# The order of TensorE's work in each step: H and the output projection ahead of the attention products

## Chip, cores and metric

The kernel runs on the eight cores of one Trainium2 chip. Each core takes an eighth of the batch and none waits for another. The time is that of the slowest core, in microseconds (us) of device time, and the median of several executions is given.

## What is computed

The input x has 1024 images of 64 rows (C), 14 positions (SEQ) and 64 channels (EMB). It is normalised in groups of two channels over each image, attention over the 14 positions follows in each row, and x is added. Cut to what matters:

```python
x_n = (g - mean(g)) / sqrt(var(g) + 1e-5)            # per image, groups of 2 channels
q, k, v = x_n @ Wq.T + bq, x_n @ Wk.T + bk, x_n @ Wv.T + bv
energy = einsum('bcqd,bckd->bcqk', q, k)
energy1 = einsum('al,bclv->bcav', w_c, energy)       # mixed over positions
energy1 = layernorm(energy1) * ln_g + ln_b           # over the last axis
att = softmax(energy1 / sqrt(EMB))
out = x + einsum('bcal,bclv->bcav', att, v)
```

## The kernel before

A core has 128 images and works on them in 64 pairs; two images lie on the 128 partitions as two sets of 64 channels. Two pairs make a unit, and the softmax part runs once a unit on both pairs. All arithmetic is in float32.

The code is written for each engine by itself. Every engine walks through the same numbered steps (`for q in STEPS`, from -5 to 72), issues its instructions in the order in which they stand there, and waits on semaphores. No scheduler moves anything. Step q handles several pairs, each at another stage:

- **H** (L678, `h_columns`), for pair q+1: TensorE multiplies the scaled product of Wq and Wk with x into `ps_h`. ScalarE turns `ps_h` into `hbd` (L386, `h_out`, two instructions), with bias and scale.
- **E** (L696, `energies`), for pair q: 32 small matmuls of `hbd` with x into `ps_e`; ScalarE copies it out as `en` (L376). TensorE executes each float32 matmul as two instructions, so E has 64 in the trace.
- **Mixing** (L662), in even steps for the unit of pairs q-2 and q-1: w_c times `en` into `ps_m`. VectorE then takes the sums `esum` (L514) and the centred values `cent` (L520), ScalarE the squares `sq` (L422), and VectorE, ScalarE and GpSimd make the layer norm and softmax (`lrs`, `t`, `tmax`, `ex`, `den`, `att`). VectorE transposes `att`, and eight DMAs bring it to `att_bd`.
- **Attention products** (Z, L635, `attended`), for pair q-8 (`Z_LAG`): 32 small matmuls of x's rows with `att_bd` into `ps_z`, 64 in the trace. ScalarE copies `ps_z` to `zt` (L395, `z_out`).
- **Output projection** (O, L684, `outputs`), for pair q-9 (`O_LAG`): Wv, scaled, times `zt` into `ps_o`. VectorE adds bias and x (L554, `result`), and a DMA stores the pair.
- Statistics for the group norm: VectorE's `bn_stats`, then two small matmuls in odd steps (`group_means`, L647 and L648), VectorE's `gneg` to `gvar`, GpSimd's `gscale` and `gshift` (L306), and in even steps two small matmuls for the biases (`bias_products`, L654 and L655).

What sets the order around the change: `wait_for_h(q + 1)` waits until `hbd` of pair q is written, which also says that `ps_h` is free. `wait_for_outputs(q - 9)` waits for `zt` and the scaled Wv of pair q-9 and for the result of pair q-10. `attended(q - 8)` waits for `att_bd`, for x's rows and for `zt` of pair q-9. H and O are issued in turn, eight matmuls in all, so both wait behind the waits of both. ScalarE's queue in step q is, in this order:

```python
energies_out(q - 1); first_rsqrt(u)      # the latter in odd steps
z_out(q - Z_LAG)
exponential(u - 1)                       # even steps
scaled_a(q + 2); scaled_v(q - Z_LAG)
squares(u)                               # even steps
h_out(q + 1)
mean_square(q + STATS_LEAD)
```

`z_out` waits for the last attention product of its step, and `h_out` for the last H matmul. Both Z and H are present in steps 8 to 62: 28 even ones and 27 odd ones. Steps before 8 have no Z, those after 62 no H.

Of the kernel before, what the change touches and what calls it, by code (L numbers as in the profile page):

```python
# [31 lines left out]
Z_LAG = 8  # L32
# [9 lines left out]
def conv_preact_kernel(nc, x_t, x_rows, consts, out_t, SEQ, EMB):  # L42
# [4 lines left out]


    NP, _, COLS = x_t.shape
    ROWS = PAIR * SEQ  # L50
    DATA = 2 * ROWS
# [11 lines left out]
    with ExitStack() as ctx:  # L63
# [137 lines left out]
        def after(eng, semaphore, value):  # L201
            if value > 0:
                eng.wait_ge(semaphore, value)

        def has(q):
            return 0 <= q < NP

        def unit(u):
            return 0 <= u < NU

        def fills(q, slots=X_SLOTS):
            return (q // slots + 1) * DMA

        def moves(u):
            return (u // BD_SLOTS + 1) * MOVES * DMA
# [7 lines left out]
        def batch(b):  # L223
            return slice(EMB * b, EMB * b + EMB)

        def other(b):
            return batch(SETS - 1 - b)
# [388 lines left out]
        def _(pe):  # L616
# [9 lines left out]
            def attended(q):  # L626
                u = q // UNIT
                pe.wait_ge(att_moved[u % BD_SLOTS], moves(u))
                pe.wait_ge(xs_loaded[q % XS_SLOTS], fills(q, XS_SLOTS))
                after(pe, zt_ready, q)  # L630
                for i in range(BLOCKS):
                    for c in range(2):
                        for b in range(SETS):
                            rows = slice(FOUR * c, FOUR * (c + 1))
                            z = nc.tensor.matmul(ps_z[other(b), c, i * DATA:(i + 1) * DATA],  # L635
                                                 xs[rows, q % XS_SLOTS, b, i],
                                                 att_bd[rows, u % BD_SLOTS, b, :, q % UNIT, i, 0:ROWS],
                                                 start=True, stop=True)
                z.then_inc(z_mm, 1)

            def group_means(q):
                m = q // GN_PAIRS % 2
                pe.wait_ge(square_ready, q + GN_PAIRS)
                after(pe, gvar_ready, groups(q - GN_PAIRS))
                after(pe, o_bias_ready, groups(q - GN_PAIRS))
                after(pe, cent_ready, q // UNIT - 2)
                nc.tensor.matmul(group_moments[:, OWN], part["group"], moments[:, m], start=True, stop=True)  # L647
                nc.tensor.matmul(group_moments[:, OTHER], part["group_other"], moments[:, m], start=True,  # L648
                                 stop=True).then_inc(gm_mm, 1)

            def bias_products(q):
                k = q % B_SLOTS
                pe.wait_ge(gshift_ready, groups(q))
                nc.tensor.matmul(h_sums, a_bd[:], gshift[:, k:k + GN_PAIRS], start=True, stop=True)  # L654
                nc.tensor.matmul(o_sums, part["wv_bd"], gshift[:, k:k + GN_PAIRS], start=True,  # L655
                                 stop=True).then_inc(bias_mm, 1)

            def mixing(u):
                pe.wait_ge(en_ready, UNIT * (u + 1))
                after(pe, cent_ready, u)  # L660
                for s in range(PAIR):
                    m = nc.tensor.matmul(mixed, part[f"mix{s}"],  # L662
                                         en[:, u % 2, :, :, :, s].rearrange("p j u i k -> p (j u i) k"),
                                         start=s == 0, stop=s == PAIR - 1)
                m.then_inc(mix_mm, 1)

            def wait_for_h(q):
                pe.wait_ge(a_wts_ready, q + 1)
                pe.wait_ge(xt_loaded[q % X_SLOTS], fills(q))
                after(pe, hbd_ready, SETS * q)  # L670

            def wait_for_outputs(q):
                pe.wait_ge(v_wts_ready, q + 1)
                pe.wait_ge(zt_ready, q + 1)
                after(pe, res_ready, 2 * q)

            def h_columns(q, b, j):
                h = nc.tensor.matmul(ps_h[batch(b), j, 0:HALF], a_wts[batch(b), q % W_SLOTS],  # L678
                                     columns(q, HALF * j, HALF)[batch(b)], start=True, stop=True)
                if j == SIDES - 1:  # L680
                    h.then_inc(h_mm, 1)

            def outputs(q, b, c):
                o = nc.tensor.matmul(ps_o[batch(b), c, 0:HALF], v_wts[other(b), q % W_SLOTS],  # L684
                                     zt[other(b), q % 2, c], start=True, stop=True)
                if c == 1:
                    o.then_inc(o_mm, 1)

            def energies(q):
                pe.wait_ge(hbd_ready, SETS * (q + 1))  # L690
                after(pe, en_ready, q)
                for j in range(2):
                    for i in range(BLOCKS):
                        for c in range(2):
                            g, m = 2 * i + c, BLOCKS * j + i
                            e = nc.tensor.matmul(ps_e[FOUR * c:FOUR * c + TALL, m * ROWS:(m + 1) * ROWS],  # L696
                                                 hbd[:, q % 2, 2 * g + j].rearrange("p b w -> p (b w)")[:, 0:TALL],
                                                 columns(q, g * DATA + j * ROWS, ROWS), start=True, stop=True)
                e.then_inc(e_mm, 1)

            for q in STEPS:
                u = q // UNIT - 1
                if has(q - Z_LAG):
                    attended(q - Z_LAG)
                if has(q + 1):
                    wait_for_h(q + 1)
                if has(q - O_LAG):
                    wait_for_outputs(q - O_LAG)
                for j in range(SIDES):
                    for b in range(SETS):  # L710
                        if has(q + 1):
                            h_columns(q + 1, b, j)
                        if has(q - O_LAG):
                            outputs(q - O_LAG, b, j)
                if q % UNIT == 1 and has(q + 3):
                    group_means(q + 3)
                if q % UNIT == 0 and has(q + 2):
                    bias_products(q + 2)
                if q % UNIT == 0 and unit(u):
                    mixing(u)  # L720
                if has(q):
                    energies(q)
# [84 lines left out]
```

## Time and profile before

| | |
|---|---|
| median of three runs | 543.57 us (540.82 to 545.29) |
| the profiled execution | 539.31 us |
| its slowest core, core 6 | span 537.4 us, mean granted clock 0.932 |
| spans of the other cores | 514.4 to 536.9 us |
| TensorE busy, matmuls and weight loads | 83% and 56% of the span |
| VectorE, ScalarE, GpSimd busy | 59%, 62%, 53% |

The profile follows the slowest core. The span is the time from the first to the last instruction; the execution's own time is 1.9 us longer. No engine is busy all the time, so waits between engines set the length of a step, and they are read from the order of time within a pair of steps.

### The profile page before, as it was taken

The numbers are of one execution on the slowest core, as the hardware profiler recorded it, in microseconds if no ns is written. First come the engines' busy times: TensorE is split into PE (matmuls) and PEld (weight loads), VectorE is DVE, ScalarE is ACT, GpSimd is POOL, SyncE is SP. The second block draws the span as 40 slices with busy tenths as digits, with TensorE's granted clock in tenths as the row PEclk, the third lists the DMA queues.
The fourth block names the chain that finished last, engine by engine and source line by source line (L and its number), as shares of the span: only waits on it lengthen the run. The fifth ranks groups of instructions, "written<-read, shape, count | busy, mean of one in ns | idle before, by whom it ended". The sixth has DMA issues, their size and how long they took to land.

```text
span 537.4 us, 22873 instructions; the slowest of 8 cores (514.4 to 537.4 us)
## 1 busy us (share of the span) xinstructions
PE 444.6 (83%) x9608; PEld 300.8 (56%) x9608; DVE 317.7 (59%) x712; ACT 332.3 (62%) x609; POOL 283.0 (53%) x428
## 2 busy tenths in 40 slices
PE   1798889887887988879879889888888988788665
PEld 1364547664665565646656656656665666555432
DVE  7322443774776476747756756767775777455542
ACT  1445544777677575757776767767765777765221
POOL 4414444665665364656664664656655666655510
PEclk9995676998999898999999989999998999999699
DMA  8960013388787668496886697788787666656675
GB/s 228 327 215 1 2 41 113 114 252 253 218 257 243 211 185 285 155 265 228 239 274 199 183 288 221 211 257 255 230 303 205 223 224 193 183 177 193 190 210 208
DMA packets 40181, 111.00 MB, mean 207 GB/s; under 512 B 7184, under 2 KB 7184, under 8 KB 40080
## 3 DMA queue, kind: packets, MB, share of 16 engines
q1 hardware_dynamic: 39936, 109.08, 64.9%
q8 instruction: 76, 1.25, 1.0%
q10 hardware_dynamic: 144, 0.47, 0.4%
q14 instruction: 25, 0.20, 0.1%
HBM read 63.39 MB, written 29.36 MB: 173 GB/s over the span
## 4 chain that ended last, share of the span: by engine, by line
PE 48%; POOL 21%; issue 18%; DVE 4%; ACT 2%; SPq 1%; DMA 1%; POOLq 1%; DVEq 0%; ACTq 0%
PE ps_h L678 13%; PE ps_e L696 11%; PE ps_m L662 10%; PE ps_z L635 6%; POOL att L326 4%; POOL cg L318 4%; POOL t L348 3%; PE ps_o L684 3%; POOL gscale L303 3%; POOL t L344 3%; PE ps_m L654 2%; DVE cent L520 2%; ACT hbd L386 2%; PE ps_m L655 1%; PE ps_m L647 1%
## 5 line engine op out<-in xcount | busy, mean ns | idle before, releaser
L678 PE MATMUL ps_h<-xt,a_wts 64*64 64x448 f32 x512 | 130.9, 630 | 41.9 <-issue 30.8
L386 ACT ACTIVATE hbd<-ps_h,h_bias,gscale 64x896 f32<-64x896 f32 x128 | 139.2, 1088 | 14.5 <-PE ps_h L678 12.8
L554 DVE SCALAR_TENSOR_TENSOR res<-ps_o,o_bias,xt 128x448 f32<-128x448 f32 x128 | 81.4, 678 | 105.9 <-PE ps_o L684 105.9
L696 PEld LDWEIGHTS ps_e<-xt,hbd 128*60 128x60 f32 x4096 | 124.9, 141 | 25.2 <-issue 24.7
L696 PE MATMUL ps_e<-xt,hbd 128*60 128x28 f32 x4096 | 131.9, 222 | 1.8 <-issue 1.8
L684 PE MATMUL ps_o<-zt,v_wts 64*64 64x448 f32 x512 | 121.5, 593 | 10.2 <-DVE res L554 10.2
L318 POOL TENSOR_TENSOR cg<-cent,g_all 128x448 f32<-128x448 f32 x32 | 36.5, 1142 | 131.7 <-DVE cent L520 131.7
L635 PE MATMUL ps_z<-att_bd,xs 64*64 64x56 f32 x4096 | 81.0, 227 | 16.2 <-issue 13.0
L678 PEld LDWEIGHTS ps_h<-xt,a_wts 64*64 64x64 f32 x512 | 40.6, 149 | 78.9 <-issue 78.3
L635 PEld LDWEIGHTS ps_z<-att_bd,xs 64*64 64x64 f32 x4096 | 71.1, 139 | 20.2 <-issue 13.5
L472 DVE BATCH_NORM_STATS2 stats<-xt 128x6 f32<-128x448 f32 x128 | 77.9, 616 | 1.5 <-DMA xt<-in_x_t 1.5
L395 ACT ACTIVATE zt<-ps_z 128x896 f32<-128x896 f32 x64 | 58.1, 908 | 32.1 <-PE ps_z L635 32.0
L422 ACT ACTIVATE sq<-cent 128x448 f32<-128x448 f32 x32 | 18.5, 577 | 90.8 <-DVE cent L520 90.8
L662 PE MATMUL ps_m<-en,const 128*128 128x448 f32 x128 | 58.9, 582 | 2.8 <-issue 2.8
L326 POOL TENSOR_TENSOR att<-ex,rden_s 128x896 f32<-128x896 f32 x32 | 55.1, 1721 | 2.5
L514 DVE TENSOR_REDUCE esum<-ps_m 128x32 f32<-128x448 f32 x32 | 20.0, 625 | 47.3 <-PE ps_m L662 47.3
L684 PEld LDWEIGHTS ps_o<-zt,v_wts 64*64 64x64 f32 x512 | 35.0, 141 | 20.7 <-issue 18.9
L546 DVE STREAM_TRANSPOSE att_t<-att 128x1024 f32<-128x1024 f32 x32 | 39.6, 1237 | 8.8 <-POOL att L326 8.8
L376 ACT ACTIVATE en<-ps_e 128x448 f32<-128x448 f32 x64 | 34.8, 543 | 10.4 <-PE ps_e L696 9.0
L427 ACT ACTIVATE ex<-t 128x448 f32<-128x448 f32 x32 | 18.4, 575 | 34.1 <-POOL t L312 34.0
L348 POOL TENSOR_TENSOR t<-t,b_all 128x448 f32<-128x448 f32 x32 | 36.5, 1140 | 2.5
L322 POOL TENSOR_TENSOR rden_s<-rden,const 128x64 f32<-128x64 f32 x32 | 9.4, 295 | 49.3 <-DVE rden L540 49.3
(59 smaller groups left out, 498.4 us busy)
## 6 DMA issues: line engine op xcount, KB each, us to landing
xs<-in_x_rows SPq DMA_DIRECT2D x64, 512.0 KB, 5.8
xt<-in_x_t SPq DMA_DIRECT2D x64, 448.0 KB, 6.9
out_t<-res SPq DMA_DIRECT2D x64, 448.0 KB, 5.2
att_bd<-att_t SPq DMA_DIRECT2D x256, 64.0 KB, 2.8
const<-in_consts ACTq DMA_DIRECT2D x1, 463.0 KB, 6.9
```

What stands on the lines that cost most here:

```text
L318: nc.gpsimd.tensor_tensor(cg[:], cent[:], g_all[:], ALU.mult).then_inc(cg_ready, 1)
L326: nc.gpsimd.tensor_tensor(att[:, :, 0:ROWS].rearrange("p n (s k) -> p n s k", s=PAIR), ex[:].unsqueeze(2).to_broadcast([P, NB, PAIR, SEQ]) ...
L348: nc.gpsimd.tensor_tensor(t2[:], t1[:], b_all[:], ALU.add).then_inc(t2_ready, 1)
L386: nc.scalar.activation(hbd[batch(b), q % 2, :, b, 0:ROWS].rearrange("p (y h) w -> p y h w", y=SIDES), ps_h[batch(b), :, 0:HALF].rearrange( ...
L395: nc.scalar.activation(zt[:, q % 2], ps_z[:, :, 0:HALF], ACT.Copy).then_inc(zt_ready, 1)
L472: nc.vector.bn_stats(stats[:, q % 2, j], columns(q, HALF * j, HALF)).then_inc(bn_ready, 1)
L554: nc.vector.scalar_tensor_tensor(out=res[:, q % RES_SLOTS].rearrange("p (i c w) -> p i c w", c=2, w=DATA)[:, :, c], in0=ps_o[:, c, 0:HALF] ...
L635: z = nc.tensor.matmul(ps_z[other(b), c, i * DATA:(i + 1) * DATA], xs[rows, q % XS_SLOTS, b, i], att_bd[rows, u % BD_SLOTS, b, :, q % UNIT ...
L662: m = nc.tensor.matmul(mixed, part[f"mix{s}"], en[:, u % 2, :, :, :, s].rearrange("p j u i k -> p (j u i) k"), start=s == 0, stop=s == PAI ...
L678: h = nc.tensor.matmul(ps_h[batch(b), j, 0:HALF], a_wts[batch(b), q % W_SLOTS], columns(q, HALF * j, HALF)[batch(b)], start=True, stop=True)
L684: o = nc.tensor.matmul(ps_o[batch(b), c, 0:HALF], v_wts[other(b), q % W_SLOTS], zt[other(b), q % 2, c], start=True, stop=True)
L696: e = nc.tensor.matmul(ps_e[FOUR * c:FOUR * c + TALL, m * ROWS:(m + 1) * ROWS], hbd[:, q % 2, 2 * g + j].rearrange("p b w -> p (b w)")[:, ...
```

## The change

On TensorE, in each step, the attention products of pair q-8 are issued behind the H and O matmuls instead of ahead of them. Nothing else is moved, and the other engines' queues stay as they are.

```diff
             for q in STEPS:
                 u = q // UNIT - 1
-                if has(q - Z_LAG):
-                    attended(q - Z_LAG)
                 if has(q + 1):
                     wait_for_h(q + 1)
                 if has(q - O_LAG):
...
                             h_columns(q + 1, b, j)
                         if has(q - O_LAG):
                             outputs(q - O_LAG, b, j)
+                if has(q - Z_LAG):
+                    attended(q - Z_LAG)
                 if q % UNIT == 1 and has(q + 3):
                     group_means(q + 3)
                 if q % UNIT == 0 and has(q + 2):
                     bias_products(q + 2)
```

TensorE before, from the end of an even step (mixing, then E) through an odd step to its first small matmul:

```order
L662 MATMUL ps_m<-en,const 128x448 x2
L696 MATMUL ps_e<-xt,hbd 60x28 x32
L635 MATMUL ps_z<-att_bd,xs 64x56 x32
L678 MATMUL ps_h<-xt,a_wts 64x448
L684 MATMUL ps_o<-zt,v_wts 64x448
...
L678 MATMUL ps_h<-xt,a_wts 64x448
L684 MATMUL ps_o<-zt,v_wts 64x448
L647 MATMUL ps_m<-moments,const 128x4
```

Z (L635) stands between E and the next H here. The line of dots stands for two more pairs of H and O.

TensorE at the same place after the change:

```order
L662 MATMUL ps_m<-en,const 128x448 x2
L696 MATMUL ps_e<-xt,hbd 60x28 x32
L678 MATMUL ps_h<-xt,a_wts 64x448
L684 MATMUL ps_o<-zt,v_wts 64x448
...
L678 MATMUL ps_h<-xt,a_wts 64x448
L684 MATMUL ps_o<-zt,v_wts 64x448
L635 MATMUL ps_z<-att_bd,xs 64x56 x32
L647 MATMUL ps_m<-moments,const 128x4
```

What moved is Z: nothing is left between E and H, and it now stands between the last O and the small matmuls. The dots stand for the same two pairs.

In the even step after the change, what follows H and O on TensorE:

```order
L678 MATMUL ps_h<-xt,a_wts 64x448
L684 MATMUL ps_o<-zt,v_wts 64x448
L635 MATMUL ps_z<-att_bd,xs 64x56 x32
L654 MATMUL ps_m<-gshift,a_bd 128x2
L655 MATMUL ps_m<-gshift,const 128x2
L662 MATMUL ps_m<-en,const 128x448 x2
```

Before, the bias matmuls followed the last O; now Z has come between them and stands ahead of mixing too.

ScalarE's queue, which is the same before and after, in an odd step:

```order
L376 ACTIVATE en<-ps_e 128x2x224
L431 ACTIVATE lln<-ssum,ln_eps 128x32
L434 ACTIVATE lve<-ssum,ln_eps 128x32
L438 ACTIVATE lrs0<-lln 128x32
L395 ACTIVATE zt<-ps_z 128x896
L403 ACTIVATE a_wts<-aw,gscale 128x64
L409 ACTIVATE v_wts<-aw,gscale 128x64
L386 ACTIVATE hbd<-ps_h,h_bias,gscale 64x32x28 x2
```

Nothing moved in it: the copy of `ps_z` stands ahead of `hbd`, as before.

## Rows read from the trace of the kernel before

**Rows 1.** Spans and mean granted TensorE clock of the cores; the slowest.

```profile
core 6: 537.4 us, clock 0.932
```

**Rows 2.** TensorE's waits: waiting line, releaser, total us, times, longest us.

```profile
PE ps_h L678 <- issue: 30.8, 25, 1.3
PE ps_z L635 <- issue: 13.0, 9, 2.5
PE ps_m L662 <- issue: 2.8, 1, 2.8
```

**Rows 3.** Order of time, core 6, odd step: start us, us, instruction, idle before.

```profile
288.06 1.15 PE L635 MATMUL ps_z<-att_bd,xs 64*64 64x56 f32 x64
288.08 2.20 ACT L386 ACTIVATE hbd<-ps_h,h_bias,gscale 64x896 f32<-64x896 f32 x2
...
290.49 0.56 PE L678 MATMUL ps_h<-xt,a_wts 64*64 64x448 f32 x1 [1.27 <-issue]
...
291.70 0.90 ACT L395 ACTIVATE zt<-ps_z 128x896 f32<-128x896 f32 x1
...
292.15 0.39 PE L647 MATMUL ps_m<-moments,const 128*128 128x4 f32 x2
...
292.69 1.95 PE L696 MATMUL ps_e<-xt,hbd 128*60 128x28 f32 x64
...
292.98 2.20 ACT L386 ACTIVATE hbd<-ps_h,h_bias,gscale 64x896 f32<-64x896 f32 x2
...
294.06 0.15 DVE L484 TENSOR_SCALAR gneg<-ps_m 128x4 f32<-128x4 f32 x1
...
294.57 1.16 PE L635 MATMUL ps_z<-att_bd,xs 64*64 64x56 f32 x64
...
295.62 0.56 PE L678 MATMUL ps_h<-xt,a_wts 64*64 64x448 f32 x1
```

**Rows 4.** The even step that follows, same view and core.

```profile
297.21 0.19 POOL L306 TENSOR_TENSOR gshift<-gneg,gscale 128x2 f32<-128x2 f32 x1
...
297.46 0.38 PE L654 MATMUL ps_m<-gshift,a_bd 128*128 128x2 f32 x2
...
297.93 1.75 PE L662 MATMUL ps_m<-en,const 128*128 128x448 f32 x4
...
299.61 1.95 PE L696 MATMUL ps_e<-xt,hbd 128*60 128x28 f32 x64
...
301.03 0.58 ACT L422 ACTIVATE sq<-cent 128x448 f32<-128x448 f32 x1 [1.63 <-DVE cent L520]
...
301.49 1.15 PE L635 MATMUL ps_z<-att_bd,xs 64*64 64x56 f32 x64
301.51 2.19 ACT L386 ACTIVATE hbd<-ps_h,h_bias,gscale 64x896 f32<-64x896 f32 x2
...
303.91 0.56 PE L678 MATMUL ps_h<-xt,a_wts 64*64 64x448 f32 x1 [1.27 <-issue]
```

**Rows 5.** Same view, step 64, where ScalarE waits for Z.

```profile
491.65 1.15 PE L635 MATMUL ps_z<-att_bd,xs 64*64 64x56 f32 x64
...
492.87 0.92 ACT L395 ACTIVATE zt<-ps_z 128x896 f32<-128x896 f32 x1 [0.56 <-PE ps_z L635]
```

**Rows 6.** Same view, core 7, warm-up without Z: H of step 5.

```profile
50.06 2.51 PE L678 MATMUL ps_h<-xt,a_wts 64*64 64x448 f32 x6 [2.30 <-ACT hbd L386]
```

**Rows 7.** Line 386, core 7, 24 to 64 us: who waited for it, us, times.

```profile
  PE ps_h L678: 6.9, 3
```

**Rows 8.** Core 7, warm-up: stretch, length, busy by engine, granted clock, DMA.

```profile
37.00:41.12 4.12, 4.09 (x76) 2.92 (x76) 0.52 (x4) 3.89 (x9) 2.18 (x6) 1.00 0.00 0
50.03:55.54 5.51, 5.48 (x76) 3.22 (x77) 1.85 (x7) 3.90 (x9) 4.98 (x9) 0.74 0.01 3
63.58:67.00 3.42, 3.39 (x11) 1.18 (x11) 0.23 (x1) 1.82 (x7) 2.96 (x7) 0.57 0.02 5
```

**Rows 9.** Same view, core 6, all steps that hold both H and Z.

```profile
96.00:488.00 392.00, 338.61 (x8092) 235.73 (x8092) 255.75 (x575) 276.44 (x509) 229.30 (x348) 0.97 0.72 225
```

## Prediction

> **What bounds the kernel now.** I began with the spans of the cores [rows 1], to know whose profile this is, and then read TensorE's waits [rows 2]. The largest is 30.8 us of H "on issue", 25 times at 1.2 to 1.3 us: once in nearly each of the 27 odd steps. "Issue" is the profile's word for a wait it can't assign. The order of time shows what it is. In the odd step H starts at 290.49, and the second `hbd` instruction of the step before ended at 288.08 + 2.20 = 290.28, 0.21 us earlier [rows 3]; one pair of steps later it is 303.91 against 301.51 + 2.19 = 303.70, again 0.21 us [rows 4]. So in odd steps H waits for ScalarE's `hbd`.
>
> From here on, times count from the start of H, within a step. The odd step has H and O together for 1.66 us (to 292.15), the small matmuls for 0.54, E for 1.88 (to 294.57) and Z for 1.05; the next H follows Z without a wait at 5.13 [rows 3]. Its `hbd` was ready at 292.98 + 2.20 = 295.18, that is at 4.69, so there were 0.44 us to spare. The even step runs from 295.62 to 303.91, 8.29 us. TensorE starts mixing at 2.31, and from there the way leads through VectorE to `sq` and `hbd` on ScalarE and back to H, 5.98 us later [rows 4]; Z lies inside that way and hides. A pair of steps takes 13.42 us. The kernel is bound by this loop through TensorE and ScalarE, not by any engine's busy time.
>
> **The odd step after the change.** Z moves behind O: it starts at 1.66 and its matmuls end the step's issue at 2.71. No instruction is added. E then starts at 3.25 and is through at 5.13, the same place as the end of Z now. The new H would start there if `hbd` were ready. But ScalarE's queue has the copy of `ps_z` ahead of `hbd`. Today that copy starts at 1.21 (291.70), long after Z (289.21), so it waits for nothing from TensorE [rows 3]. Behind the moved Z it must wait. Where ScalarE visibly waits for Z, the copy starts 1.22 us after Z started [rows 5], so now at 1.66 + 1.22 = 2.88. From its start to the end of `hbd` is 295.18 - 291.70 = 3.48 us, with the two weight scalings between [rows 3]: `hbd` is ready at 6.36, and H follows 0.21 later at 6.57. The step grows from 5.13 to 6.57, by **1.44 us**. What queues behind the waiting copy on ScalarE is just this: the scalings, `hbd`, a mean square, and `en` for the next mixing, which has room until 3.18 of the even step.
>
> Could something else end later there? VectorE's `gneg` reads the small matmuls at 294.06, or 3.57 [rows 3]; moved behind Z they are through at about 3.25, so that chain, and with it GpSimd's `gshift`, keeps its distance from H. SP's queue holds the loads of x's rows and the attention moves, which wait for earlier Zs; they fill buffers that Z reads three steps later, and a Z that comes 2.7 us later in its step (1.05 ahead of H's start to 1.66 behind it) leaves them most of that.
>
> **The even step.** Today the bias matmuls wait for `gshift`, which ends at 297.40; they start at 297.46, 1.84 after H, and mixing 0.47 later [rows 4]. With H 1.44 us later, `gshift` is there 0.34 us after H, so that wait of some 0.2 us goes. In its place stands Z: bias matmuls at 1.66 + 1.05 = 2.71, mixing at 3.18 instead of 2.31. The 5.98 us from mixing to the next H don't change: ScalarE copies `ps_z` at 2.88 to 3.8 and is free long before `sq` (3.10 after mixing starts [rows 4]). VectorE gets O's result as early as now. The step grows by **0.87 us**, and Z no longer fills TensorE's wait for `hbd`: E ends near 6.74 and H starts at 9.16, a wait of about 2.4 us.
>
> **Ends.** The first Z (in step 8) no longer stands ahead of an H, mixing in step 64 comes a Z later, and in the last steps, where Z waits for its DMA, one O slips ahead of it. Each is about 1 us, with signs that cancel; I take -1 and keep 3 either way.
>
> **Sum at an unchanged clock.** 27 x 1.44 + 28 x 0.87 = 38.9 + 24.4 = 63.3 us, less 1: 62. On the profiled execution's 539.3 that is 601.6. The median lies 4.3 us above that execution, so 606 against the median.
>
> **The clock.** The new wait of 2.4 us in each pair can be found in this trace: in the warm-up, where there is no Z, H waits for `hbd` by the same way. Core 7 shows three such waits, 6.9 us in total [rows 7], one of them 2.30 us [rows 6]. After the first, TensorE keeps the 2.4 GHz level, and the step takes 4.12 us at a granted clock of 1.00. After the second the clock falls to 1.2 GHz for a while: 0.74 in the mean over a step of 5.51 us. After the third it is 0.57 over 3.4 us [rows 8]. So two of three such waits were followed by a slow stretch, and one stretch cost 5.51 - 4.12 = 1.39 us, in a step which, as those after the change, has H's matmuls on the path. Today's waits of 1.27 us [rows 3, 4] cause none by themselves: in the whole part with H and Z the clock is 0.97 [rows 9], which is 2 x 0.03 x 392 = 24 us at the slow level. The stretch in rows 8 had 2 x 0.26 x 5.51 = 2.9 us of it, so these 24 us cost about 24 / 2.9 x 1.39 = 11.5 us today.
>
> How many stretches will there be? Bounds: none at all (-11.5), or two in each pair (75 - 11.5), if the odd step's new wait of 1.4 us, a little over today's 1.27, counts as well. I take one in each pair, since after one of these waits a pair has nothing longer than it had in the warm-up: 27 x 1.39 = 37.5, less 11.5 which they replace, **+26**. Two of three would give +13.5. The sum is 601.6 + 26 = 627.6, and against the median **632 us**.
>
> **Rivals.**
>
> *The clock holds.* If the denser loop (O and Z are in it, which the warm-up lacks) keeps the clock, the time is 606, or some 595 if today's slow stretches go too. For it speaks the first of core 7's three waits, against it the other two. Chance 0.17.
>
> *Both waits drop the clock.* The wait of 1.4 us in odd steps adds a second stretch per pair: 632 + 37 = 669. Against it: 25 waits of up to 1.3 us passed without [rows 2]. Chance 0.14.
>
> *Faster: the supply of instructions.* TensorE's Z stalls nine times "on issue" for 13.0 us and mixing once for 2.8 [rows 2], mostly with nothing awaited from another engine. If these are the fetching of code, longer waits let it run ahead: the 15.8 us go, and the 11.5 us of slow clock behind them, 543.6 - 27 = 516. That decides only if a pair grows by less than 27 / 27.5 = 1.0 us, so if ScalarE reached `hbd` without waiting for Z and mixing weren't put off. Both queues are in order and show the opposite. Chance 0.02 for faster, 0.02 for a draw; as a part of the first case it only takes up to 16 us off.
>
> The Trainium skill (Runtime: NRT & Kernel Launch, Instruction fetch mechanics) says that the sequencer streams code ahead on a DMA queue of its own and that crossing a block is mostly hidden. By that rule these stalls would be something else, and the saving 0 rather than 15.8; no row here settles it.
>
> **How the numbers follow.** Likeliest is one slow stretch per pair, 632 (618 to 645 with two of three, with the ends, and with stalls partly hidden), chance 0.65. The clock that holds reaches down to 602, below which I leave 0.06 out; the second stretch reaches up to 669, and I cut it at 662 for the case that only some pairs have it, leaving out about 0.1. A change of 1% is about what a measurement of this kernel can tell from none. All cases but the last rival are slower by over 10%: slower 0.96, same 0.02, faster 0.02.
>
> **What would show it.** In the changed kernel's order of time, the odd step should have `zt` 1.22 us after Z starts, with ScalarE idle before it and released by Z; the step from H to H about 6.6 us and the even one about 9.2 at full clock; TensorE's waits at H some 1.4 and 2.4 us, 54 times, for over 90 us in total. In the steps with both H and Z the granted clock should fall from 0.97 to about 0.91 (27 stretches of some 3 us in about 480). The prediction is wrong if `hbd` is ready before E ends in odd steps, if mixing doesn't come later, or, in size, if the slow stretches don't come once per pair.

## Result, and the profile after

The changed kernel is slower: 608.3 us median of four runs (606.7 to 609.0) against 542.2 for the kernel before, a ratio of 1.120 (95% interval 1.113 to 1.127). The forecast was 632, with 602 to 662 as its range. The sign, the places and the number of slow stretches of the clock were as forecast; the size was 24 us too large. The case that was held likeliest came, but its own band of 618 to 645 does not hold 608.3.

The profiled execution took 608.99 us, 69.7 more than that of before. Its slowest core, by the view of the cores [rows 1]:

```profile
core 3: 607.1 us, clock 0.888
```

TensorE's waits, in the same columns as [rows 2]:

```profile
PE ps_h L678 <- issue: 97.8, 52, 2.5
...
PE ps_o L684 <- ACT v_wts L409: 8.2, 6, 1.8
PE ps_h L678 <- ACT hbd L386: 7.8, 4, 2.3
```

and ScalarE's:

```profile
ACT zt L395 <- PE ps_z L635: 168.0, 64, 5.0
```

H now waits 97.8 us in place of 30.8, twice in nearly each pair of steps. ScalarE's copy of `ps_z` waits for Z all 64 times. And two rows of [rows 2] are gone: Z and mixing no longer stall "on issue" at all on this core.

An odd step in order of time, the answer to [rows 3], from core 6 early in the loop, where the clock was still high: start us, us, instruction, idle before.

```profile
88.13 0.56 PE L678 MATMUL ps_h<-xt,a_wts 64*64 64x448 f32 x1 [2.36 <-issue]
...
89.66 1.13 PE L635 MATMUL ps_z<-att_bd,xs 64*64 64x56 f32 x64
...
90.88 0.92 ACT L395 ACTIVATE zt<-ps_z 128x896 f32<-128x896 f32 x1 [1.44 <-PE ps_z L635]
...
91.26 1.95 PE L696 MATMUL ps_e<-xt,hbd 128*60 128x28 f32 x64
92.17 2.20 ACT L386 ACTIVATE hbd<-ps_h,h_bias,gscale 64x896 f32<-64x896 f32 x2
94.57 0.56 PE L678 MATMUL ps_h<-xt,a_wts 64*64 64x448 f32 x1 [1.37 <-issue]
```

The copy starts 1.22 us after Z, ScalarE having sat idle for it; `hbd` ends at 94.37, 3.49 after the copy began; H follows 0.20 later. TensorE was through with E at 93.21 and waited 1.37 us. From H to H it is 6.44 us.

An even step, the answer to [rows 4], from core 3:

```profile
325.34 0.56 PE L678 MATMUL ps_h<-xt,a_wts 64*64 64x448 f32 x1 [1.37 <-issue]
...
325.49 0.20 POOL L306 TENSOR_TENSOR gshift<-gneg,gscale 128x2 f32<-128x2 f32 x1
...
326.86 1.13 PE L635 MATMUL ps_z<-att_bd,xs 64*64 64x56 f32 x64
...
327.93 0.38 PE L654 MATMUL ps_m<-gshift,a_bd 128*128 128x2 f32 x2
...
328.39 1.75 PE L662 MATMUL ps_m<-en,const 128*128 128x448 f32 x4
...
330.07 1.95 PE L696 MATMUL ps_e<-xt,hbd 128*60 128x28 f32 x64
...
331.98 2.20 ACT L386 ACTIVATE hbd<-ps_h,h_bias,gscale 64x896 f32<-64x896 f32 x2
...
334.38 0.97 PE L678 MATMUL ps_h<-xt,a_wts 64*64 64x448 f32 x1 [2.36 <-issue]
```

Mixing starts 3.05 after H instead of 2.31, and 5.99 us later comes the next H, the same way as before (5.98). `gshift` is early. H waits 2.36 us, and its first matmul then takes 0.97 instead of 0.56: the clock has fallen.

Busy time and granted clock of that even step, of the odd one behind it, and of the whole part with H and Z, in the columns of [rows 8]:

```profile
325.31:334.35 9.04, 6.68 (x152) 4.75 (x153) 5.28 (x12) 5.44 (x10) 2.58 (x5) 0.99 0.58 169
334.35:342.37 8.02, 6.66 (x148) 4.63 (x148) 4.34 (x10) 4.93 (x11) 5.99 (x10) 0.80 0.63 229
```

```profile
95.40:555.40 460.00, 358.92 (x8092) 251.53 (x8092) 253.50 (x575) 278.69 (x509) 229.64 (x347) 0.90 0.61 193
```

The odd step takes 8.02 us with a slow stretch in it, 1.58 more than at full clock. Even and odd together are 17.06 us, and so it goes on, pair after pair: 27 x 17.06 = 460.6, and the part took 460.0. The same part took 392.0 before [rows 9].

### The profile page after: what moved, and what is told of

Its sections match the earlier page's. It is cut to its first block, busy times and chain, and to the rows that moved or that the text cites. A ratio compares the mean times of both kernels' runs of the same rounds, so it can differ in the third digit from the quotient of the medians.

```text
span 607.1 us, 22873 instructions; the slowest of 8 cores (591.7 to 607.1 us)
## 1 busy us (share of the span) xinstructions
PE 463.5 (76%) x9608; PEld 316.4 (52%) x9608; DVE 315.5 (52%) x712; ACT 334.8 (55%) x609; POOL 283.6 (47%) x428
## 4 chain that ended last, share of the span: by engine, by line
PE 72%; issue 19%; DVE 2%; ACT 2%; POOL 1%; POOLq 0%; DVEq 0%; ACTq 0%
PE ps_h L678 25%; PE ps_e L696 19%; PE ps_z L635 10%; PE ps_m L662 9%; PE ps_o L684 4%; PE ps_m L654 2%; PE ps_m L647 2%; ACT hbd L386 1%; PE ps_m L655 1%; PE ps_m L648 1%; DVE res L554 1%; DVE cent L520 1%; DVE esum L514 0%; POOLq L63 0%; POOL att L326 0%
## 5 line engine op out<-in xcount | busy, mean ns | idle before, releaser
L678 PE MATMUL ps_h<-xt,a_wts 64*64 64x448 f32 x512 | 163.9, 772 | 109.4 <-issue 97.8
L684 PE MATMUL ps_o<-zt,v_wts 64*64 64x448 f32 x512 | 154.3, 734 | 17.0 <-DVE res L554 8.8
L678 PEld LDWEIGHTS ps_h<-xt,a_wts 64*64 64x64 f32 x512 | 46.5, 176 | 158.7 <-issue 158.3
L635 PEld LDWEIGHTS ps_z<-att_bd,xs 64*64 64x64 f32 x4096 | 83.9, 143 | 41.4 <-issue 41.2
L635 PE MATMUL ps_z<-att_bd,xs 64*64 64x56 f32 x4096 | 79.9, 224 | 0.0
L662 PE MATMUL ps_m<-en,const 128*128 128x448 f32 x128 | 57.6, 573 | 0.0
L684 PEld LDWEIGHTS ps_o<-zt,v_wts 64*64 64x64 f32 x512 | 39.7, 168 | 24.0 <-issue 14.9
L303 POOL TENSOR_TENSOR gscale<-gve,minus_half 128x4 f32<-128x4 f32 x32 | 33.0, 1031 | 2.7
L299 POOL TENSOR_SCALAR gve<-gvar 128x4 f32<-128x4 f32 x32 | 7.7, 242 | 56.5 <-DVE gvar L496 53.4
```

What stands on the lines that cost most here:

```text
L662: m = nc.tensor.matmul(mixed, part[f"mix{s}"], en[:, u % 2, :, :, :, s].rearrange("p j u i k -> p (j u i) k"), start=s == 0, stop=s == PAI ...
```

## Where the 69.7 us come from

- 27 pairs at full clock, 6.44 + 9.04 = 15.48 instead of 13.42 us: +55.6.
- A slow stretch in each pair, 17.06 - 15.48 = 1.58: +42.7.
- What the kernel before spent beyond 27 x 13.42 = 362.3 of its 392: -29.7, of which 17.6 are its stalls on issue (15.8 in [rows 2], and one of 1.8 at E). The other 12.1 were not measured apart; the prediction had put 11.5 on its slow stretches.
- Start and end: the first H of the loop comes 0.8 us earlier, the end takes 2.3 longer. In the last steps O now waits for the scaled Wv (`v_wts`, 8.2 us in six waits above), which ScalarE makes behind its copy of `ps_z`.

These make 70.1 against the measured 69.7; 27 pairs of 17.06 us are 0.6 more than the part took.

## Experiments

Times are medians; the kernel before, run beside them, had 543.3 us for the first four, 545.8 for the next four, 545.9 for the three after them and 545.4 for the last.

**1 and 2. Each half of the change alone.** Z is behind H and O in even steps only:

```diff
+                if q % UNIT == 1 and has(q - Z_LAG):
+                    attended(q - Z_LAG)
...
-                if has(q - Z_LAG):
+                if q % UNIT == 0 and has(q - Z_LAG):
                     attended(q - Z_LAG)
```

> Z behind H and O in even steps only; odd steps keep Z ahead. My theory (Z put ahead of mixing lengthens the even step; ScalarE's queue lengthens the odd one): the even step is 9.16 us from H to H instead of 8.29, the odd one 4.9 instead of 5.13 (ScalarE's copy of ps_z doesn't wait there). Z still stands in the wait for hbd that ends the even step, so that wait stays under 1.4 us and no slow stretch of the clock comes with it. A pair is 14.06 us, 0.64 over before: 542 + 27 x 0.64 = 559 if today's stalls and slow stretches stay, 530 if they go (29 us). Rival (each of the two moves costs about half of the 66 us): 575.

Measured: 541.8 us, ratio 0.9995 (0.994 to 1.005). Two steps of core 0 at full clock:

```profile
340.14 0.56 PE L678 MATMUL ps_h<-xt,a_wts 64*64 64x448 f32 x1 [1.28 <-issue]
...
345.04 0.56 PE L678 MATMUL ps_h<-xt,a_wts 64*64 64x448 f32 x1 [0.75 <-issue]
...
354.08 0.56 PE L678 MATMUL ps_h<-xt,a_wts 64*64 64x448 f32 x1 [1.27 <-issue]
```

The odd step is 4.90 and the even one 9.04: the pair, 13.94, is 0.52 longer than before, or 14 us in all. The time lies between the two forecasts, 559 with the stalls and 530 without. TensorE's waits show what paid for the longer pair: the stalls at Z and mixing are nearly gone on this core (on the others 1.7 to 10.7 us are left at Z, mixing and E, against 10.9 to 19.1 in the kernel before):

```profile
PE ps_h L678 <- issue: 50.3, 50, 1.4
...
PE ps_m L662 <- issue: 1.0, 1, 1.0
PE ps_z L635 <- issue: 0.3, 1, 0.3
```

The other half, Z behind H and O in odd steps only, has the two conditions exchanged:

```diff
+                if q % UNIT == 0 and has(q - Z_LAG):
+                    attended(q - Z_LAG)
...
-                if has(q - Z_LAG):
+                if q % UNIT == 1 and has(q - Z_LAG):
                     attended(q - Z_LAG)
```

> Z behind H and O in odd steps only; even steps keep Z ahead. My theory: the odd step is 6.57 us at full clock, because hbd queues behind the copy of ps_z; the even one 8.1. Nothing stands in the wait for hbd at the even step's end, so it is 2.4 us long and a slow stretch of some 1.35 us follows in each pair: 16.0 us per pair, 542 + 27 x 2.6 = 612 if today's stalls and slow stretches stay, 583 if they go. Rival (each half costs the same): 575.

Measured: 601.9 us, ratio 1.097 (1.084 to 1.110), in the forecast band. The two halves don't cost the same: the odd one alone makes nearly all of the loss. At full clock its steps take 6.44 and 8.12 us (core 2), 1.14 more a pair than before, or 31 us. The rest goes with its clock, which is low (0.86 to 0.90 on the eight cores); it is the half with the long wait at the end of the even step.

**3. ScalarE's queue, odd steps.** On the changed kernel `hbd` goes ahead of the copy of `ps_z` in odd steps:

```diff
-                if has(q - Z_LAG):
+                if q % UNIT == 0 and has(q - Z_LAG):
                     z_out(q - Z_LAG)
...
                 if has(q + 1):
                     h_out(q + 1)
+                if q % UNIT == 1 and has(q - Z_LAG):
+                    z_out(q - Z_LAG)
```

> The changed order on TensorE; on ScalarE, in odd steps, hbd goes ahead of the copy of ps_z. My theory (the odd step waits because hbd stands behind that copy): hbd is ready about 4.1 us after H and the copy at 5.0, E ends at 5.1, so the odd step falls from 6.57 to about 5.2 at full clock, and the time by 27 x 1.35 = 36 us to 572. The even step with its wait of 2.4 us and the slow stretch stay. Rival (the odd step is long for Z's own time on TensorE or the slow clock, whatever ScalarE's order): 608.

Measured: 605.4 us, ratio 1.108 (1.100 to 1.116). As a time this is the rival's number, but the step says otherwise. Core 1, an odd step at full clock, from its H on:

```profile
400.64 0.56 PE L680 MATMUL ps_h<-xt,a_wts 64*64 64x448 f32 x1 [2.36 <-issue]
...
402.45 2.21 ACT L386 ACTIVATE hbd<-ps_h,h_bias,gscale 64x896 f32<-64x896 f32 x2
...
404.69 0.92 ACT L395 ACTIVATE zt<-ps_z 128x896 f32<-128x896 f32 x1
...
405.86 0.56 PE L680 MATMUL ps_h<-xt,a_wts 64*64 64x448 f32 x1
```

`hbd` is ready before E ends, and the step takes 5.2 us, as forecast. The clock took the gain back: 0.82 in the loop, against 0.90. Below is the loop, then three pairs of it, from H to H:

```profile
96.00:540.00 444.00, 380.40 (x7952) 272.57 (x7948) 252.28 (x569) 276.06 (x502) 227.43 (x346) 0.82 0.65 197
```

```profile
273.27:324.48 51.21, 43.97 (x901) 31.35 (x901) 29.05 (x67) 31.36 (x58) 25.70 (x39) 0.80 0.66 203
```

That is 17.07 us a pair, as in the changed kernel, though at full clock a pair would take 5.22 + 9.04 = 14.26. The forecast had one slow stretch of some 1.4 us for each long wait; here there is one long wait a pair, and the clock costs 2.8 us. Nor does every such wait bring a slow H: the 2.36 us shown above passed at full clock, as did some 80 of 200 on the eight cores.

**4 and 5. The clock by itself.** Matmuls that nobody uses fill the waits behind E of the changed kernel, first seven in the even step:

```diff
+FILLERS = 7
...
                 if has(q):
                     energies(q)
+                if q % UNIT == 0 and has(q) and has(q - Z_LAG):
+                    pe.wait_ge(zt_ready, q - Z_LAG + 1)
+                    for _ in range(FILLERS):
+                        nc.tensor.matmul(ps_z[:, 0, HALF:HALF + FOUR], part["group"], columns(q, 0, FOUR),
+                                         start=True, stop=True)
```

> The changed kernel with seven more matmuls of 128x64 (their output is used by nobody) behind E in even steps, in the wait of 2.4 us. They cut the idle time to about 1 us. My theory of the clock (the long idle time is what lowers it, once per pair): the granted clock returns to about 1.0 in the loop, a pair falls from 17.06 to 15.7 us and the time by 27 x 1.33 = 36 us, to 572, although more work is done. Rival (the clock falls for the loop's lower activity as a whole, or the slow stretch lies off the path): 608 or more.

Measured: 607.8 us, ratio 1.113 (1.104 to 1.122); the clock in the loop is 0.90 as before. But the slow stretch has moved. Core 0:

```profile
358.18 0.97 PE L679 MATMUL ps_h<-xt,a_wts 64*64 64x448 f32 x1 [1.37 <-issue]
...
366.38 1.77 PE L727 MATMUL ps_z<-xt,const 128*128 128x64 f32 x14
368.80 0.56 PE L679 MATMUL ps_h<-xt,a_wts 64*64 64x448 f32 x1 [0.65 <-issue]
```

After the filled wait, now 0.65 us, H runs at 0.56 us a matmul. After the odd step's wait of 1.37 us, which in the changed kernel passes at full clock, it runs at 0.97, and a pair takes 6.44 + 10.62 = 17.06 us again. So the theory missed, and the stretch does not need the long wait. Then both were filled, with nine matmuls in even and five in odd steps:

```diff
-FILLERS = 7
+FILLERS = (9, 5)
...
-                if q % UNIT == 0 and has(q) and has(q - Z_LAG):
+                if has(q) and has(q - Z_LAG):
...
-                    for _ in range(FILLERS):
+                    for _ in range(FILLERS[q % UNIT]):
```

> The changed kernel with matmuls of 128x64 that nobody uses behind E in both waits for hbd: nine in even steps, five in odd ones. With seven in the even wait alone the slow stretch moved to the odd wait of 1.4 us. Theory (idle time on TensorE is what lowers the clock, either wait suffices): with both filled the granted clock in the loop is near 1.0, the pair is 6.44 + 9.04 = 15.5 us instead of 17.06, and the time falls by 27 x 1.57 = 42 us to 566. Rival (the loop's activity as a whole is too low): it stays at 605 to 610.

Measured: 590.0 us, ratio 1.082 (1.074 to 1.090), with more work done than in the changed kernel. The clock in the loop of the slowest core is 0.96:

```profile
94.00:536.90 442.90, 427.99 (x8850) 339.13 (x8850) 256.02 (x575) 278.93 (x509) 228.94 (x348) 0.96 0.64 200
```

Most pairs now take 6.44 + 9.04 us without a slow stretch, so the waits had a part in the stretch that came in every pair, and at least 18 us of the changed kernel's time are the clock's. That idle time is what lowers it isn't shown: the added matmuls cut the idle time and raise the activity at once, so the rival isn't out, and in run 3 one of two waits went and the clock fell further. The other 24 of the expected 42 us didn't come. H's waits are down to 0.6 us at most, but stalls on issue are back, and on this core slow stretches stand behind some of them:

```profile
PE ps_h L679 <- issue: 6.3, 28, 0.6
PE ps_e L697 <- issue: 5.7, 6, 1.5
...
PE ps_z L727 <- issue: 0.9, 1, 0.9
```

**6, 7 and 8. ScalarE's queue, all steps.** First the kernel before, with `hbd` ahead of the squares:

```diff
-                if q % UNIT == 0 and unit(u):
-                    squares(u)
                 if has(q + 1):
                     h_out(q + 1)
+                if q % UNIT == 0 and unit(u):
+                    squares(u)
```

> The kernel before; on ScalarE hbd goes ahead of the squares in even steps. Theory (the even step is set by the way mixing, cent, sq, hbd in ScalarE's queue): hbd is ready near 6.0 us after H, E and Z end at 6.9, so H no longer waits, the even step falls from 8.29 to 7.0 and the time by 27 x 1.3 = 35 us to 507 if the stalls on issue stay as they are. Rival (the next limit, VectorE's or GpSimd's chain, or stalls that grow once no wait is left, takes it back): 525 to 545.

Measured: 540.3 us, ratio 0.983 (0.970 to 0.996). H's waits for `hbd` are nearly gone (2.7 us are left), but the rival's band was right: the bias matmuls wait for `gshift`, and the stalls go on.

```profile
PE ps_m L654 <- POOL gshift L306: 26.0, 19, 3.7
PE ps_z L635 <- issue: 12.5, 10, 2.3
...
PE ps_e L696 <- issue: 7.7, 10, 1.6
```

Then `hbd` first of all, the same queue with both orders on TensorE:

```diff
-                if has(q - Z_LAG):
-                    z_out(q - Z_LAG)
-                if q % UNIT == 0 and unit(u - 1):
-                    exponential(u - 1)
                 if has(q + 2):
                     scaled_a(q + 2)
                 if has(q - Z_LAG):
                     scaled_v(q - Z_LAG)
-                if q % UNIT == 0 and unit(u):
-                    squares(u)
                 if has(q + 1):
                     h_out(q + 1)
+                if has(q - Z_LAG):
+                    z_out(q - Z_LAG)
+                if q % UNIT == 0 and unit(u - 1):
+                    exponential(u - 1)
+                if q % UNIT == 0 and unit(u):
+                    squares(u)
```

> The kernel before; on ScalarE hbd goes ahead of the copy of ps_z, the exponential and the squares in every step. Theory: as with hbd ahead of the squares alone, 507, since the copy of ps_z waits for nothing where Z is ahead of H. Rival: the later copy of ps_z now makes O wait, some 1 us per step, 27 x 2 = 54 us over that run.

Measured with Z ahead of H: 542.1 us (537.8 to 548.0), not told apart from the kernel before. Neither the 507 of the theory nor the rival's 54 us came.

> The changed order on TensorE, with the same queue on ScalarE: hbd ahead of the copy of ps_z, the exponential and the squares in every step. Theory (the change costs only through hbd's place in ScalarE's queue): hbd is ready 4.1 us after H in both kinds of step, before E ends at 5.1 and 6.7, so H never waits, no slow stretch comes, and a pair takes 5.2 + 6.8 = 12.0 us: 608 - 27 x 5.06 = 472, or some 500 if stalls on issue come back (29 us). It is within 1% of the same queue with Z ahead of H. Rival (Z's place behind H costs by itself): 580 to 608.

Measured with Z behind H, the changed order: 530.7 us, ratio 0.973 (0.966 to 0.979). This decides the main question. The same order on TensorE that costs 66 us with the old queue on ScalarE is 2.7% faster than the kernel before with the new one, and no slower than Z ahead of H with that same queue (542.1; within 1% was expected). So Z's place behind H costs nothing where `hbd` does not wait behind the copy and the squares. The size was over-forecast: 472 to 500 were expected. TensorE's waits show part of why:

```profile
PE ps_m L654 <- POOL gshift L306: 22.0, 18, 3.5
PE ps_e L696 <- issue: 17.0, 12, 2.7
...
PE ps_z L635 <- issue: 4.7, 7, 1.3
```

**9, 10 and 12. What the stalls on issue are.** They went from 17.6 us to none, which the prediction's sum didn't have. In the kernel before most fall into the middle of Z, behind its waits for semaphores; the order of time shows one, on core 6 and then on core 7:

```profile
127.14 1.04 PE L635 MATMUL ps_z<-att_bd,xs 64*64 64x56 f32 x56
130.64 0.48 PE L635 MATMUL ps_z<-att_bd,xs 64*64 64x56 f32 x8 [2.47 <-issue]
```

```profile
109.09 1.04 PE L635 MATMUL ps_z<-att_bd,xs 64*64 64x56 f32 x56
110.63 0.34 PE L635 MATMUL ps_z<-att_bd,xs 64*64 64x56 f32 x8 [0.51 <-issue]
```

TensorE waits for semaphores only ahead of Z's first matmul, so these are no wait for data. And some have fixed places in the program: this one, ahead of the last eight matmuls of Z in step 14, stands on all eight cores (0.51 to 4.13 us), and so does one ahead of the last four in step 24 (1.30 to 3.39). The kernel before, without loading x's rows after the first four pairs:

```diff
-                after(sp, z_mm, q - XS_SLOTS + 1)
+                if q >= XS_SLOTS:
+                    return
                 sp.dma_start(xs[:, k].rearrange("p b i e -> p (b i e)"), x_rows[q]).then_inc(xs_loaded[k], DMA)
...
-                pe.wait_ge(xs_loaded[q % XS_SLOTS], fills(q, XS_SLOTS))
+                pe.wait_ge(xs_loaded[q % XS_SLOTS], DMA)
```

> The kernel before without the loads of x's rows after the first four pairs; later pairs multiply those old rows, so the result isn't the reference's. It asks what the stalls on issue are (17.6 us at Z, mixing and E before, none after the change). Theory A (TensorE uses up its instructions faster than they are fetched where E, Z, H and O follow each other without a wait): the stalls stay, 12 us or more, time 535 to 543. Theory B (the fetch or the data wait behind the other DMA traffic, of which this takes away a third): the stalls go and with them the slow stretches, 514.

Measured: 508.9 us, ratio 0.935 (0.930 to 0.940). With 79.5 MB moved instead of 111, the stalls are nearly gone:

```profile
PE ps_z L636 <- issue: 0.8, 2, 0.4
```

And with x's rows loaded a second time into a spare buffer, 144.6 MB:

```diff
+                after(sp, xd_loaded[k], fills(q - XS_SLOTS, XS_SLOTS))
+                sp.dma_start(xd[:, k], x_rows[q]).then_inc(xd_loaded[k], DMA)
```

> The kernel before with x's rows loaded a second time into a buffer that nobody reads. Theory A (as for the run without these loads): stalls within a few us of 17.6, time 543 to 550. Theory B: stalls of 25 us or more, time over 560.

Measured: 583.7 us, ratio 1.066 (1.057 to 1.075), with more than twice the stalls:

```profile
PE ps_z L641 <- issue: 29.9, 14, 4.5
...
PE ps_e L702 <- issue: 8.1, 7, 1.8
```

Theory B holds and A falls: with more of other DMA traffic these stalls grow. On the eight cores they come to 0 to 2.5 us at 79.5 MB, 10.9 to 19.1 at 111 and 23.6 to 38.7 at 144.6, here again with the two at steps 14 and 24. The changed kernel moves the same bytes in more time, 183 GB/s against 207, so its lower rate might spare it. The last run gives it the second load too (the same two lines):

> The changed kernel with x's rows loaded a second time into a buffer that nobody reads, which gives about 237 GB/s, more than the 207 of the kernel before. The stalls on issue grew with the DMA traffic there (0.8 us at 79.5 MB, 17.6 at 111, 40 at 144.6). It asks why the changed kernel has none. Theory C (TensorE's waits for hbd in each step give the supply of instructions time): still few stalls, under 10 us at Z, mixing and E, and 608 to 618. Theory D (its lower DMA rate, 183 GB/s, spares it): stalls of 18 us or more, 625 to 650.

Measured: 620.3 us, ratio 1.135 (1.127 to 1.143), at 234 GB/s:

```profile
PE ps_e L702 <- issue: 6.9, 9, 1.8
...
PE ps_z L641 <- issue: 1.2, 2, 0.6
```

That is 8.1 us of stalls where the old order has 38 at the same bytes, and fewer than the 17.6 of the kernel before at a lower rate. So the waits cover most of them (theory C); the time is 2 us above its band. Run 8 is the other side of it: the changed order with hardly any wait for `hbd` has 21.7 us of them again, at 211 GB/s. What TensorE lacks in a stall isn't shown by any run. That it is instructions is the reading that fits, and that two stalls stand at the same matmul on every core speaks for it.

**11. The next limit.** On the version of run 8, VectorE makes `gvar` ahead of the transpose, and GpSimd the group scale ahead of the layer norm:

```diff
-                    if has(q + 2):
-                        group_scale(q + 2)
...
                     if unit(u - 1):
                         normalise_attention(u - 1)
+                    if has(q + 3):
+                        group_scale(q + 3)
                     if unit(u):
                         layer_norm(u)
...
+                    if has(q + 3):
+                        group_variance(q + 3)
                     if unit(u - 1):
                         transpose_attention(u - 1)
-                    if has(q + 3):
-                        group_variance(q + 3)
```

> The changed order on TensorE, hbd first in ScalarE's queue, and the group scale earlier: VectorE makes gvar ahead of the attention transpose, and GpSimd makes gscale and gshift in the odd step ahead of the layer norm. With hbd first alone the bias matmuls waited 22.0 us for gshift, which stood behind the layer norm in GpSimd's queue. Theory: that wait goes, TensorE is bound by its own work, 5.2 + 6.8 us per pair, and the time falls by at least 22 us from 531, to 490 to 509; what is left over 27 x 12.0 is stalls on issue, which then grow since no wait is left to cover them. Rival: the stalls take all of it back, 525 to 531.

Measured: 533.2 us, ratio 0.975 (0.969 to 0.981), no better than without. The wait for `gshift` fell from 22.0 to 2.7 us, and in its place H waits for the copy of `ps_z`, which now stands last:

```profile
PE ps_h L678 <- ACT zt L395: 20.4, 16, 2.2
PE ps_e L696 <- issue: 13.1, 8, 3.0
...
PE ps_m L654 <- POOL gshift L306: 2.7, 2, 2.5
```

So neither the theory nor its rival: a third wait took the gain, and the clock of the cores was lower too, 0.88 to 0.92 against 0.91 to 0.95 in run 8.

## Why the prediction was right, and where its size was off

- **The odd step** was forecast from 5.13 to 6.57, through ScalarE's copy that holds `hbd` back, and measured 6.44 at full clock. Each link was there (1.22, 3.49 and 0.20 us), only Z starts 1.53 after H instead of 1.66. With `hbd` ahead of the copy the same step was 5.2 (run 3), so the link is shown.
- **The even step** was forecast from 8.29 to 9.16 and measured 9.04. Alone, in run 1, it gave 9.04 as well; that it is `hbd` behind the squares that passes the later mixing on to H is read from the order of time, and fits runs 6 and 8. Both steps together were 63.3 in the sum; at full clock they came to 55.6.
- **The clock**: one slow stretch per pair was the forecast, and one per pair it was, at 1.58 us rather than 1.39, 42.7 instead of 37.5. The rival in which the clock holds is out, and so is that of two stretches a pair for this kernel. But that a stretch of fixed cost belongs to each long wait, on which the 37.5 rest, was in part luck: in run 4 the stretch came behind the wait of 1.37 us instead, and in run 3 one long wait a pair cost 2.8 us. Both came to the same 17.06 to 17.07 us a pair. Why isn't shown.
- **The term that failed** is one that the sum didn't hold: it took off the 11.5 us of today's slow stretches but kept the 15.8 us of stalls on issue, which stood among the rivals as a part of up to 16. All of them went, 17.6 with one at E. That and the 7.7 us of the two steps, less 5.2 on the clock and 2.5 at the ends, are 17.6 of the 18.6 us by which the sum (627.6 - 539.3 = 88.3) missed the measured 69.7. The range held because its low end was that of the clock that holds, a case that did not come.
- The Trainium skill (Runtime: NRT & Kernel Launch, Instruction fetch mechanics) has the fetch mostly hidden. If the stalls are the fetch, 17.6 us in the kernel before and 38 in run 10 were not hidden; no run here shows whether they are.

## What to carry to other kernels

Before moving work on one engine, follow where the other engines' in-order queues pick it up: here the moved products added no work. In odd steps they held up ScalarE's copy of `ps_z`, and in even ones mixing and with it the squares, and each of these stood ahead of `hbd`, for which the critical loop waits. Whoever moves work on one engine should look at its consumers' places in the next engine's queue as well: with `hbd` first there, the same order on TensorE was faster than the kernel before (run 8). Count also what a new wait covers or uncovers: it can hide stalls that cost time before, and TensorE's clock can be lower with it.

## What the hardware showed beyond that

- TensorE's granted clock fell behind a wait of 1.37 us in each pair of run 4, while waits of 1.27 and 1.28 in the kernel before and in run 1, and of 2.36 in run 3 and at the start of the changed kernel's loop (core 6, 88.13), passed at full clock: the length of the wait before it doesn't decide alone. In the changed kernel all eight cores settled at 17.06 us a pair with one slow stretch in each. On core 2 it first began in the midst of H: five successive pairs began with a matmul of 0.66, 0.74, 0.82, 0.91 and 0.98 us.
- A gain on the critical step can be lost wholly to the clock: run 3 cut the odd step by 1.2 us at full clock, the clock went from 0.90 to 0.82, and a pair stayed at 17.07 us.
- TensorE stalls with nothing awaited grow with the DMA traffic: 0.8 us at 79.5 MB, 17.6 at 111, 38 at 144.6 on the slowest core, in the same order of work, and two of them stand at the same matmul of the program on all eight cores.
